# Trainium2: reordered weight loads, sign tiles and last stores in a mixer and ternary feed-forward kernel

## What was changed

1. In the second tile (e = 0 loads for tile 1) the i weights are loaded ahead of g. VectorE casts them behind A instead of behind the scan. ScalarE makes SI and SG of tile 0 before it casts g. The three constants are loaded behind the i weights instead of at the very start.
2. The last `transposes` moves from behind unit 3 into its middle, and p1(0) moves from behind unit 7 to ahead of unit 4. For this the banks of BX and BZ are exchanged (4 and 0).
3. Set 0 of sign tiles gets tiles of its own (AQ), is loaded ahead of the first fd weights, and is made by ScalarE around the first two SILUs. The last `rows_out` moves ahead of the second SILU. S1 is written over part 2 of its set, as before, but through `parts_of(i)`.
4. The products of set 0 start with p2(0), p6(0), p7(0).
5. `row_stats` becomes `row_sums` and `row_scale`; in the last block the scale comes behind the next row tile's first addition. The last row tile is normalised in four parts of 512 columns and stored in four.

```diff
+    if _e == 0:
+        for _h in range(2):
+            plan(L_I, (1, _h), "v")
     for _h in range(2):
         if _e + 1 < NC_:
             plan(L_G, (_e + 1, _h), "s")
...
+for _part in range(4):
+    plan(L_A, (0, _part), "s")
 for _i in (0, 1):
     for _h in range(2):
         plan(L_WD, (_i, _h), "s")
-for _i in (0, 1):
-    for _part in range(4):
-        plan(L_A, (_i, _part), "s")
+for _part in range(4):
+    plan(L_A, (1, _part), "s")
...
+        AQ = [at(f"AQ{n}", [128, HALF], F8, r3 + 65536 + 1024 * n) for n in range(4)]
...
-            sync.dma_start(out=IDB[:], in_=idb_in[:, :]).then_inc(cin, 16)
-            sync.dma_start(out=IDF[:], in_=idf_in[:, :]).then_inc(cin, 16)
-            sync.dma_start(out=WN[:], in_=wn_in[:, :]).then_inc(cin, 16)
...
                         sync.wait_ge(x_in[NC_ - 1], 16)
+                        for h in range(2):
+                            stage(L_I[1, h], wi[1, :, cols(h)])
+                        sync.dma_start(out=IDB[:], in_=idb_in[:, :]).then_inc(cin, 16)
+                        sync.dma_start(out=IDF[:], in_=idf_in[:, :]).then_inc(cin, 16)
+                        sync.dma_start(out=WN[:], in_=wn_in[:, :]).then_inc(cin, 16)
                     for h in range(2):
                         stage(L_G[e + 1, h], wg[e + 1, :, cols(h)])
...
-            sync.wait_ge(s_out, NT)
-            sync.dma_start(out=out[T - 128:T, 0:HALF],
-                           in_=x2(NT - 1)[:, 0:HALF]).then_inc(stored, 16)
-            sync.wait_ge(v_out, 1)
-            sync.dma_start(out=out[T - 128:T, HALF:D],
-                           in_=x2(NT - 1)[:, HALF:D]).then_inc(stored, 16)
+            for n in range(2):
+                sync.wait_ge(v_out, n + 1)
+                sync.dma_start(out=out[T - 128:T, HALF + 512 * n:HALF + 512 * n + 512],
+                               in_=x2_part(NT - 1, 2 + n)).then_inc(stored, 16)
+                sync.wait_ge(s_out, NT + n)
+                sync.dma_start(out=out[T - 128:T, 512 * n:512 * n + 512],
+                               in_=x2_part(NT - 1, n)).then_inc(stored, 16)
...
-            BX, BR, BY, BZ = 0, 1, (2, 3), 4
+            BX, BR, BY, BZ = 4, 1, (2, 3), 0
...
                 if n == 4:
-                    transposes(NT - 1)
+                    p1(0)
                     tensor.wait_ge(s_xq, 2 * NT)
...
+                    if n == 3 and c == 8:
+                        transposes(NT - 1)
...
-            p1(0)
+            p2(0)
+            p6(0)
             p7(0)
             for i in range(NW):
-                p6(i)
-                p2(i)
+                if i >= 1:
+                    p6(i)
+                    p2(i)
...
+                if e == 0:
+                    cast(L_I, 1, 1, pe_i)
...
                     if last and o == 3:
-                        row_stats(t, NT + t, 1)
+                        row_sums(NT + t)
+                    if last and o == 0 and t >= 1:
+                        row_scale(NT + t - 1)
...
                 if e == 0:
+
+                    scalar.wait_ge(pe_g, 1)
+                    scalar.activation(SG[:], PG, AF.Silu).then_inc(s_sg, 1)
+                    next_g(0)
+                    scalar.wait_ge(cin, 48)
                     scalar.wait_ge(v_x, NC_)
...
             rows_out(NT - 2)
+            part(0, 0)
+            part(0, 1)
...
             silu(v_fg, 1, GF[0], TG[1])
+            rows_out(NT - 1)
             silu(v_fg, 2, GF[2], TG[0])
-            rows_out(NT - 1)
+            part(0, 2)
+            part(0, 3)
             wd(0, 0)
...
             part(1, 0)
+            seed_y(0)
             part(1, 1)
             scalar.wait_ge(pe_first, unit("u", 1, 1))
             part(1, 2)
-            seed_y(0)
+            part(1, 3)
             keep_p7(0)
-            part(1, 3)
```

More of the change, by code:

```diff
@@ L251, in build_nc, with parts_of @@
         PF, PI, PG = PS[:, 384:1536], PS[:, 1920:3072], PS[:, 3072:4096]
+        def parts_of(i):
+            return AQ if i == 0 else AP[i % 2]
         def bank(b):
@@ L328, in down @@
                 stage(L_WD[j, h], fd[j * 128:(j + 1) * 128, cols(h)])
+            for part in range(4):
+                signs(0, part)
             for j in (0, 1):
@@ L332, in sync_program @@
                 down(j, 1)
-            for i in (0, 1):
-                for part in range(4):
-                    signs(i, part)
+            for part in range(4):
+                signs(1, part)
             for i in range(NW):
@@ L498, in tensor_program @@
                         transposes(t - 2)
[L501 to L506, removed]
-                    transposes(NT - 1)
[L508 to L520, removed]
-                    mm = tensor.matmul(bank(UNIT_BANK[n]), tile(AP[i % 2][2 * j + c // 8], c % 8),
-                                       xq_tiles[:, 4 * half:4 * half + 4, c, :],
-                                       start=(c == 0), stop=(c == NC_ - 1))
-                    if n == 7 and c == 7:
-                        mm.then_inc(pe_b12, 1)
-                mm.then_inc(pe_first, 1)
-            BX, BR, BY, BZ = 0, 1, (2, 3), 4
+            BX, BR, BY, BZ = 4, 1, (2, 3), 0
             def product(into, first, weights, moving):
@@ L565, in p2 @@
                 tensor.wait_ge(s_free, emptied(L_A[i, 1]))
-                product(BX, False, AP[i % 2][1], block(1, 0)).then_inc(pe_p2, 1)
+                tensor.wait_ge(s_y, i + 1)
+                product(BX, False, parts_of(i)[1], block(1, 0)).then_inc(pe_p2, 1)
             def p5(i):
@@ L580, in p3 @@
                 product(BZ, False, S4[i % 2], block(1, 1)).then_inc(pe_p3, 1)
+            tensor.wait_ge(s_xq, NT)
+            for n, (kind, j, half) in enumerate(UNITS):
+                i = -2 if kind == "g" else -1
+                if n == 1:
+                    transposes(NT - 2)
+                if n == 4:
+                    p1(0)
+                    tensor.wait_ge(s_xq, 2 * NT)
+                if n < 4:
+                    tensor.wait_ge(v_x1, (28, 29, 31, 32)[n])
+                else:
+                    held = UNITS[UNIT_BANK.index(UNIT_BANK[n])]
+                    if held[0] == "g":
+                        tensor.wait_ge(v_fg, gate_unit(*held[1:]))
+                    else:
+                        tensor.wait_ge(v_fp, up_unit(*held[1:]))
+                for c in range(NC_):
+                    if n == 3 and c == 8:
+                        transposes(NT - 1)
+                    if half == 0 and c % 8 == 0:
+                        tensor.wait_ge(s_free, emptied(L_A[i, 2 * j + c // 8]))
+                    mm = tensor.matmul(bank(UNIT_BANK[n]), tile(AP[i % 2][2 * j + c // 8], c % 8),
+                                       xq_tiles[:, 4 * half:4 * half + 4, c, :],
+                                       start=(c == 0), stop=(c == NC_ - 1))
+                    if n == 7 and c == 7:
+                        mm.then_inc(pe_b12, 1)
+                mm.then_inc(pe_first, 1)
             def d_mm(m, k):
@@ L863, in scalar_program, with next_g @@
                                 W0[q][:, 512 * j:512 * j + 512]).then_inc(s_c0, 1)
-            scalar.wait_ge(cin, 48)
+            def next_g(e):
+                if e >= 1:
+                    scalar.wait_ge(pe_g, e)
+                for h in range(2):
+                    load = L_G[e + 1, h]
+                    scalar.wait_ge(w[load % SLOTS], landed(load))
+                    scalar.copy(WT[(e + 1) % 2][2][:, HALF * h:HALF * h + HALF],
+                                STG[load % SLOTS][:]).then_inc(s_free, 1)
             for e in range(NC_):
@@ L963, in seed_y @@
                     scalar.wait_ge(v_fp, up_unit(i, 1))
-                scalar.copy(bank(2 + i % 2), bank(0)).then_inc(s_y, 1)
+                scalar.copy(bank(2 + i % 2), bank(4)).then_inc(s_y, 1)
             def seed_z(i):
@@ L970, in seed_z @@
                     scalar.wait_ge(v_c12, i)
-                scalar.copy(bank(4), bank(2 + i % 2)).then_inc(s_z, 1)
+                else:
+                    scalar.wait_ge(v_fg, gate_unit(0, 1))
+                scalar.copy(bank(0), bank(2 + i % 2)).then_inc(s_z, 1)
             def keep_p7(i):
```

89 lines of the change are left out of this document (41 added, 48 removed).

## The program it belongs to

```python
def mixer(x, Wi, Wf, Wg, w_norm, Wo):
    i, f, g = x @ Wi.T, x @ Wf.T, x @ Wg.T
    a = sigmoid(f)
    b = silu(i) * (1 - a)
    h = scan(h[t] = a[t] * h[t - 1] + b[t])          # along the sequence
    xg = h * silu(g)
    y = xg * rsqrt(mean(xg ** 2) + 1e-5) * w_norm
    return y @ Wo.T

def ffn(x, W_g, W_u, W_d):
    xq = quant8(norm(x))                              # whole numbers times a row scale
    p = silu(xq @ sign(W_g).T) * (xq @ sign(W_u).T)
    return p @ sign(W_d).T

x = layernorm(x + mixer(x, ...))                      # x is [1, 8192, 2048]
x = layernorm(x + ffn(x, ...))                        # hidden size 8192
```

## The kernel as it stood

| what | us |
| --- | --- |
| median of 3 runs (1759.58 to 1760.01) | 1759.65 |
| the profiled execution | 1757.56 |
| span of its slowest core, core 2 | 1756.0 |
| spans of all cores | 1749.7 to 1756.0 |
| TensorE busy with matmuls (97% of the span) | 1709.2 |
| VectorE busy (42%) | 744.1 |
| ScalarE busy (43%) | 760.7 |
| GpSimd busy (29%) | 514.2 |

### One profiled run, no edit

How to read it: one execution, slowest core, us unless ns; L and a number is a source line. 1 busy time by engine, 2 the same in 40 slices (tenths; PEclk the granted TensorE clock), 3 DMA queues, 4 the chain that set the end, 5 groups by cost and what they waited for, 6 DMA issues and landing times.

```text
span 1756.0 us, 24513 instructions; the slowest of 8 cores (1749.7 to 1756.0 us)
## 1 busy us (share of the span) xinstructions
PE 1709.2 (97%) x8316; PEld 792.3 (45%) x8368; DVE 744.1 (42%) x1027; ACT 760.7 (43%) x905; POOL 514.2 (29%) x268
## 2 busy tenths in 40 slices
PE   5899999999998999999999999999999999999997
PEld 2344444444443444444444444444444444444443
DVE  2444333435875343334334333433433343343367
ACT  1333333332346723750771375076147407614733
POOL 1000000000005631660563265056226506613610
PEclk9999999999999999999999999999999999999999
DMA  9755555541346832870782386088248608724813
GB/s 288 232 199 182 179 184 184 187 160 55 108 133 204 257 115 82 263 232 1 223 262 91 105 257 214 1 240 263 73 128 250 197 1 259 244 73 144 257 74 150
DMA packets 79898, 296.36 MB, mean 169 GB/s; under 512 B 9120, under 2 KB 9248, under 8 KB 78880
## 3 DMA queue, kind: packets, MB, share of 16 engines
q1 hardware_dynamic: 77472, 285.35, 50.3%
q0 software_dynamic: 2304, 9.44, 1.7%
HBM read 286.37 MB, written 8.39 MB: 168 GB/s over the span
## 4 chain that ended last, share of the span: by engine, by line
PE 91%; DMA 3%; DVE 2%; issue 2%; POOL 1%; ACT 1%; DVEq 0%; SPq 0%; ACTq 0%; POOLq 0%
PE PS L537 42%; PE PS L584 22%; PE PS L450 6%; PE PS L407 6%; PE PS L405 5%; PE PS L413 3%; PE PS L411 3%; DMA XS<-xt 2%; PE PS L403 1%; DVE X L839 1%; PE PS L521 1%; POOL XS L367 0%; DMA STG<-wg 0%; DMA STG<-fg 0%; DVE ST L846 0%
## 5 line engine op out<-in xcount | busy, mean ns | idle before, releaser
L584 PE MATMUL PS<-WD,P 128*128 128x512 fp8e4 x2048 | 443.9, 379 | 1.2
L373 POOL TENSOR_TENSOR S<-A,A 128x1024 fp8e4<-128x1024 fp8e4 x62 | 129.3, 2085 | 1046.9 <-ACT A L904 1046.9
L584 PEld LDWEIGHTS PS<-WD,P 128*128 128x128 bf16 x2048 | 199.6, 98 | 245.6 <-issue 6.8
L904 ACT ACTIVATE A<-STG 128x1024 fp8e4<-128x1024 f32 x256 | 268.3, 1052 | 50.6 <-DMA STG<-fu 22.8
L839 DVE SCALAR_TENSOR_TENSOR X<-PS,RS,X 128x512 f32<-128x512 f32 x256 | 191.8, 749 | 223.4 <-PE PS L584 223.3
L537 PE MATMUL PS<-XQ,S 128*128 128x512 f16 x992 | 234.3, 379 | 1.1 <-DVE XQ L784 0.6
L537 PE MATMUL PS<-XQ,A 128*128 128x512 f16 x992 | 234.3, 379 | 0.0
L537 PE MATMUL PS<-BT,A 128*128 128x512 f16 x992 | 234.2, 379 | 0.0
L971 ACT COPY PS<-PS 128x512 f32<-128x512 f32 x62 | 35.4, 570 | 429.0 <-PE PS L537 429.0
L407 PE MATMUL PS<-XB,WT 128*128 128x512 bf16 x512 | 197.0, 385 | 1.6
L405 PE MATMUL PS<-XB,WT 128*128 128x512 bf16 x481 | 185.2, 385 | 0.0
(11 more groups left out here) (92 smaller groups left out, 1408.1 us busy)
## 6 DMA issues: line engine op xcount, KB each, us to landing
STG<-fg SPq DMA_DIRECT2D x128, 512.0 KB, 5.2
STG<-fu SPq DMA_DIRECT2D x128, 512.0 KB, 5.7
STG<-fd SPq DMA_DIRECT2D x128, 512.0 KB, 5.5
STG<-wo SPq DMA_DIRECT2D x32, 512.0 KB, 6.5
STG<-wf SPq DMA_DIRECT2D x30, 512.0 KB, 5.0
STG<-wg SPq DMA_DIRECT2D x30, 512.0 KB, 6.5
STG<-wi SPq DMA_DIRECT2D x30, 512.0 KB, 4.6
XS<-xt POOLq DMA_DIRECT2D x16, 576.0 KB, 26.9
```

What stands on the lines that cost most here:

```text
L373: gpsimd.tensor_sub(S3[i % 2][:], a[0][:], a[2][:], saturate=False).then_inc(v_s3, 1)
L584: return tensor.matmul(bank(5 + m % 3), P[:, k * T + 128 * t:k * T + 128 * t + 128], WD[:, k * D + 512 * o:k * D + 512 * o + 512], start=( ...
L904: scalar.activation(dst, STG[load % SLOTS][:], AF.Sign, saturate=False).then_inc(s_free, 1)
```

## On the chip

The kernel now needs 0.84% less time.

The changed kernel takes 1744.3 us (median), the kernel before, run beside it on the same chip, 1759.4: a ratio of 0.9916, with a 95% interval from 0.9903 to 0.9928. The profiled execution took 1744.29 with a span of 1742.7 on core 0. The medians leave out executions in which the cores of one die ran longer at a lower granted clock, the means over cores leave out only the cores of that die, and of d2's profile nothing but cores 4 to 7 is read for that reason.

What follows compares the result with a forecast made beforehand. TensorE, busy 97%, bounds the kernel, so only its idle or slow stretches and the end can shrink. Core 0: 1754.7 - 4.9 - 4.1 - 3.1, less 0.3, is 1742.3; plus 1.56 and 2.1 gives 1746.0 us, range 1742.5 to 1750.

Steps and rivals of the forecast that it cites:

- i ahead of g: Second tile: TensorE's wait for i weights and the clock fall behind it go, 6.4 us on core 2, 4.9 on core 0.
- The rival of the gap moving on: Wait reappears one tile later, at tile 2's i cast, with its clock fall: 1749.4 us; chance 0.08.
- Constants: Start of SP's queue: 104 KB of loads moved behind the i weights end the input 0.3 us earlier, bounds 0 and 0.5.
- Switch: Direct units to products of quarters: net 5.6 us on core 2, 4.1 on core 0, after 1.0 for the R copy.
- Side effect: At the switch, GpSimd's work delays VectorE's subtractions: cost 0; at worst the Y seed is 1.3 us too late.
- The walk: Following the subtractions at the switch: first(6) 0.6 us late, Y seed done near 545.2, TensorE asks for it at 546.5.
- ScalarE's queue: At the switch, fd loads block later ScalarE work; slack about 1.7 us, 1764 if landing takes 25 us; rival, chance 0.01.
- the sign that the prediction named: It is wrong if over 1.5 us of wait stands ahead of p2(0) for the Y seed, or of tile 2's i.
- Scale behind the addition: Last block: VectorE's waits for ScalarE's square root go, the 32nd addition keeps TensorE's pace, 2.4 us gained; lower bound 0.
- Quarters: Last row tile: four quarter stores instead of two halves start the data 0.7 us earlier, bounds 0 and 0.8.
- the rival in which it adds up: Last stores: each pays its whole fixed cost in turn, two more add 5.0 us, total 1751.7; chance 0.04.
- Distance of the runs: The runs' median stands 2.1 us above the profiled execution, kept for the forecast; bounds 0 to 2.1.

Runs made afterwards that it cites:

- d2: The changed kernel with the last row tile stored in two halves, VectorE's half first: 1742.2 us, ratio 0.9903 to the kernel before.
- c1: The changed kernel with GpSimd's first operation on set 0 held until VectorE's four subtractions are done: 1750.3 us, ratio 0.9952 to the kernel before.
- d1: The changed kernel again without an edit, on another chip: 1742.0 us, ratio 0.9904 to the kernel before.
- a1: The kernel before with only the second tile's change (i weights ahead of g, constants behind them): 1750.4 us, ratio 0.9960.
- a3: The kernel before with only the switch to the products of quarters changed: 1751.9 us, ratio 0.9970.
- a4: The kernel before with only the row scale moved behind the next row tile's first addition in the last block: 1754.9 us, ratio 0.9987.
- b2: The changed kernel with the three constants back at the front of SyncE's queue: 1743.9 us, ratio 0.9922 to the kernel before.
- b1: The changed kernel with the last row tile stored in two halves as before, ScalarE's first: 1742.7 us, ratio 0.9916 to the kernel before.
- a2: The kernel before with only the three constants' loads moved behind the second tile's first two loads: 1754.4 us, ratio 0.9985.

## Looking back

### Why the prediction was right, and where it missed

The mechanism held: three places, three gains. That core 0 was the slowest is chance: the sum was made for two of the eight cores, and in the other executions other cores were the slowest. Core 0 had the fall of the clock behind the input in both profiles, worth 1.1 us (from the input's last cast to p5(0) cores 0 and 3 took 500.47 and 500.46 us, cores 1, 2, 4, 5 and 6 499.38 to 499.41); which cores have it changes from one execution to the next. By its steps:

- *i ahead of g*: right. Wait and clock fall gone on all cores; the i casts came even earlier (53.6 instead of 57.5). Tile 2's i cast did not become late: on core 0 VectorE starts it at 76.75 and no wait follows. The rival of the gap moving on is out.
- *Constants*: 0.3 taken, bound 0.5; measured about 1.1. This is the mis-sized term in the sum, outside its bounds: it priced the bytes at the last stretch's rate, doubled for small packets, while 384 small rows issued at the start, on SyncE's queue beside the input on GpSimd's, cost four times that.
- *Switch*: on core 2 11.92 us were gained from the input to p5(0), where 6.4 + 5.6 = 12.0 was the sum; on core 0 9.08 where it was 9.0. The R wait: 0.82 and 0.17 of modelled end, 1.0 taken. The fall of the clock behind the XQ wait is missing from it: cores 0 and 2 had none in the profile of before, cores 3 and 6 had.
- *Side effect*: cost 0 taken, 0.06 measured on seven cores and 0.5 on core 7; so small by luck. The walk gave 1.3 to spare (seed at 545.2 against a use at 546.5), and nothing was left. VectorE was held in three of the four subtractions, by 1.76, 1.20 and 1.20, and first(6) on core 2 came 1.70 us later, counted from the start of unit 4, than in c1, where nothing is held (12.39 against 10.69); the walk had 0.6. The step that failed is the walk's size: each of these operations starts while the other engine's runs, so the holding goes on from one to the next.
- *ScalarE's queue*: its rival was priced for the fd loads. Loads of sign tiles held it instead. On core 0 ScalarE stood 2.50 us for a fg load, the seed of Y for set 1 came late behind it, and p6(1) waited 0.57, which cost 0.73. On core 7 it stood 2.69 us for a fu load ahead of the seed of set 0, and p2(0) waited 0.35. This is the sign that the prediction named, below its 1.5 us. The same kernel's second profile (d1) has such a wait on core 3 alone, 0.27, behind a fu load of 1.53. The sum took nothing for this.
- *Scale behind the addition*: 2.4 taken, 2.30 measured.
- *Quarters*: 0.7 taken, bounds 0 and 0.8; measured 0.00 and -0.06 on cores 0 and 2, about 0.25 in the mean of many cores, in the lower half of the bounds. The earlier issue is there (0.63 instead of 1.31 behind the start of ScalarE's pass), but the data take 3.03 us instead of 2.62 on core 2. The Trainium skill, "DMA: Bandwidth & Descriptors", section "Anatomy of one DMA — SWDGE (gpsimd) path", puts most of a DMA's fixed 2.0 us into the receipt of its last write. These stores, issued 0.42 to 0.48 apart, end 3.6 us behind the last issue, as little as one store did before (3.8): the trace agrees that what a store pays beside its data overlaps the next store, though SyncE issues these, and the rival in which it adds up is out. It does not show how much of the 3.6 us is the receipt.
- *Distance of the runs*: +2.1 taken from one profile of before, and this failed: after, the median lies within 0.1 of the profiled execution (1744.27 and 1744.29). The distance was no constant of the program: the kernel before scattered (spread of its cores 2.7, after 1.0), and a1 alone, which takes the wait at the second tile away, brings the spread to 1.2. Without it the sum is 1743.9.

That 1743.9 is 0.4 from the measured 1744.3 is in part misses that cancel on core 0: the input 1.2 better than taken, the stretch with the seed 0.9 and the quarters 0.7 worse.

### What to carry to other kernels

When the slowest of several cores is the metric, compare the cores' waits first: a wait that hits some cores more than others costs the time more than its mean, and can bring a fall of the clock behind it. When an operation starts a constant 0.15 us behind another's end on every core, read it as a wait, not as a margin. Before forecasting from a profiled execution, take its distance from the median for scatter unless a row shows its cause. Small loads issued while the first input arrives, and thin slices of a last store, are to be priced by rows, not by bytes.

### What the runs showed of the hardware

- Three loads, together 104 KB in rows of 256, 512 and 64 bytes, issued by SyncE right behind the first tile's weights and ahead of the second tile's, delayed the input's last cast by about 1.1 us (means over eight cores: 46.9 to 47.1 us in a3, a4 and b2, 45.5 to 46.1 with the loads behind), while 104 KB at 401 GB/s are 0.26.
- 1 MB of a last store, busy time of the DMA engines: 2.62 to 3.12 us on the cores of b1 in two stores with rows of 4 KB, 2.81 to 3.50 in the changed kernel in four with rows of 2 KB.
- VectorE's f16 operation over 4,096 columns and GpSimd's fp8 one held each other in turn, three times in a row, at 3.5 to 4.05 and 3.8 to 3.9 us instead of 2.29 and 2.0.
- TensorE after its wait at the second tile, from 64 to 69 us: granted clock 0.66 to 0.68 behind 3.0 to 4.5 us of wait on four cores, 1.00 behind 0.8 to 2.0 on four others of the same execution, which is 3.4 us at 1.2 instead of 2.4 GHz, 1.7 us of lost work.
- The length of the wait alone does not decide it: the same wait of 2.7 or 2.8 us for XQ at the switch was followed by a granted clock of 0.91 from 520 to 540 us on 13 of 32 cores and of 1.00 on the other 19 (before, a1, a2, a4).
- TensorE started 0.14 or 0.15 us behind the end of the ScalarE copy that it waited for (the seed of Y, 538.07 and 538.22; the R copy, 544.23 and 544.38).
